# Transposes' halves signalled apart, residual additions tile by tile, low parts ahead of statistics

### Which function is being tuned?

```python
h = concat([cls_tok, patch_embedding(x)], axis=1)   # shifted patches, layer norm, matmul
h = h + attention(layernorm(h))                     # 12 heads of 16, relative bias
h = h + ffn(layernorm(h))                           # shared gated MLP + top 2 of 8 experts
def layernorm(x):                                   # eps 1e-5
    return (x - mean(x)) / sqrt(var(x) + eps)
def ffn(x):
    gates, idx = top_k(softmax(x @ router_w), 2)    # gates normalised to sum 1
    shared = silu(x @ ws_gate) * (x @ ws_up) @ ws_down
    routed = sum_e gate_e * (silu(x @ w_gate[e]) * (x @ w_up[e]) @ w_down[e])
    alpha  = sigmoid(x @ sg_w + sg_b)
    return alpha * shared + (1 - alpha) * routed
```

### What was edited?

- Each transpose of a first half now signals `p_ta`; the high part `XAh` of the front waits for the three first halves alone, `XB` for all six. The order of the front's transposes is changed, and the matmuls with unused results behind them are one instead of three.
- Residual additions and their statistics at the second norm go tile by tile; each tile waits for its own output projection, and the projections go to five banks of PSUM.
- At both norms VectorE computes the front's low parts ahead of the rear's variances; at the first also ahead of the rear's `bn_stats`, and `keys_third(1)` comes ahead of `rsqrt(2)`.
- The rear transposes of the second norm, which stood ahead of block `gu(2)`, stand between its gate and its up half.
- In the attention stage one low part of the feed-forward weights (features 128 to 191 of gate) is made in two halves, each behind a round of scores, the last low part is no longer between the last `normalise` and the residual additions, and one high part (`ffn_high(0, 2)`) goes ahead of the copies of the values.

```diff
         def attention_out(t):
-            c0 = D * (0, 1, 0, 0, 1)[t]
-            return PS[:, (3, 3, 4, 5, 5)[t], c0:c0 + D]
+            return PS[:, (3, 6, 4, 5, 7)[t], 0:D]
...
+            def front_transposes(n, banks):
+                transpose_first(n, banks[0], 0, 0)
+                transpose_first(n, banks[0], 1, 1)
+                transpose_last(n, banks[1], 0, 0)
+                transpose_first(n, banks[0], 2, 2)
+                transpose_last(n, banks[1], 1, 1)
+                transpose_last(n, banks[1], 2, 2)
+            def rear_transposes(n, bank):
+                for t in (3, 4):
+                    transpose_first(n, bank, t - 3, t)
+                    transpose_last(n, bank, t - 1, t)
+            front_transposes(0, (1, 2))
+            keep_warm(3, 1)
-            transposes(0, (1, 2, 1), range(3))
-            keep_warm(3, 3)
...
-            transposes(1, (0, 1, 2), (3, 4))
...
-                        gu(2 * f + half, FIRST if f == 1 and half == 1 else STEADY)
+                        if (f, half) == (1, 0):
+                            gu(2, STEADY[:5])
+                            rear_transposes(1, 2)
+                            gu(2, STEADY[5:])
+                        else:
+                            gu(2 * f + half, FIRST if f == 1 and half == 1 else STEADY)
...
-                act.wait_ge(S["p_t"], TILES * n + (3, 5)[part])
+                if part == 0:
+                    act.wait_ge(S["p_ta"], TILES * n + 3)
+                else:
+                    act.wait_ge(S["p_t"], TILES * n + 5)
                 A(XAh[:, cols], a, ACT.Copy, scale=SX).then_inc(S["a_hi"], 1)
+                if part == 0:
+                    act.wait_ge(S["p_t"], TILES * n + 3)
                 A(XB[:, cols], b, ACT.Copy, scale=SX).then_inc(S["a_hi"], 1)
...
             kq_high(7)
+            ffn_high(0, 2)
             for t in (3, 4, 5):
                 values_copy(t)
             exps(1)
-            ffn_high(0, 2)
...
-            residual(0, add_patches, (3, 4))
-            variances(2)
+            for t in (3, 4):
+                add_patches(t).then_inc(S["v_h"], 1)
             low_parts(0, (1, 2, 1), 0)
+            sums_of(0, (3, 4))
+            variances(2)
+            keys_third(1)
             rsqrt(2)
-            keys_third(1)
...
             ffn_low(0, 1)
+            up_low_half(0, 0)
             differences(2)
             normalise(0)
+            up_low_half(0, 1).then_inc(S["v_fw"], 1)
             differences(3)
-            ffn_low(0, 2)
+            ffn_low(0, 3)
             normalise(1)
             normalise(2)
-            for q in (3, 4):
+            for q in (4, 5):
                 ffn_low(0, q)
             def add_attention(t):
-                dve.wait_ge(S["p_wo"], (2, 2, 3, 5, 5)[t])
+                dve.wait_ge(S["p_wo"], t + 1)
...
             normalise(3)
-            ffn_low(0, 5)
-            residual(1, add_attention, (0, 1))
-            residual(1, add_attention, (2,))
+            for t in range(3):
+                residual(1, add_attention, (t,))
             variances(3)
...
             normed(1, range(3))
-            residual(1, add_attention, (3, 4))
+            for t in (3, 4):
+                residual(1, add_attention, (t,))
+            low_parts(1, (0, 1, 2), 0)
             variances(4)
-            low_parts(1, (0, 1, 2), 0)
             rsqrt(4)
             normed(1, (3, 4))
```

More of the change, by code:

```diff
@@ L229, in vit_kernel @@
         d_vr = [sem(f"d_vr{h}") for h in range(2)]
-        names = """p_sq p_mn p_st p_bw p_cp p_cc p_main p_bias p_t p_k p_q p_v p_s p_pt p_av p_ct p_wo p_r p_gt p_gu p_dn p_end
+        names = """p_sq p_mn p_st p_bw p_cp p_cc p_main p_bias p_ta p_t p_k p_q p_v p_s p_pt p_av p_ct p_wo p_r p_gt p_gu p_dn p_end
                    a_first a_xh a_xsq a_s0 a_bw a_sqr a_cs a_aw a_wh a_sqrt a_hi a_k a_q a_v a_exp a_pth a_chi a_dup a_sig a_gt
@@ L593, in _, with transpose_first, transpose_last @@
                 keep_warm(1, n)
[L595 to L603, removed]
-            transposes(0, (1, 2, 1), range(3))
-            keep_warm(3, 3)
+            def transpose_first(n, bank, c, t):
+                pe.wait_ge(S["v_hn"], TILES * n + t + 1)
+                nc.tensor.transpose(PS[:, bank, c * P:(c + 1) * P], hn[:, t, 0:P], ident).then_inc(S["p_ta"], 1)
+            def transpose_last(n, bank, c, t):
+                pe.wait_ge(S["a_dup"], TILES * n + t + 1)
+                nc.tensor.transpose(PS[:, bank, c * P:(c + 1) * P], hn[:, t, P:2 * P], ident).then_inc(S["p_t"], 1)
+            def front_transposes(n, banks):
[11 more added lines that the diff above has]
+            keep_warm(3, 1)
             def tokens_ready(n, half, k):
@@ L740, in wo @@
                 tok = slice(t * P, (t + 1) * P)
-                mm(attention_out(t), CA[:, tok], awst[:, 0, OC:OC + D], start=(t in (0, 2, 3)), stop=False,
+                mm(attention_out(t), CA[:, tok], awst[:, 0, OC:OC + D], start=True, stop=False,
                    skip_group_check=True)
@@ L758, in _ @@
             scores(0)
-            transposes(0, (1, 2, 1), (3, 4))
+            rear_transposes(0, 1)
             for t in range(3):
@@ L794, in _ @@
             wo(4)
-            transposes(1, (0, 1, 2), range(3))
+            front_transposes(1, (0, 1))
             def router():
@@ L829, in gu @@
                     last = mm(gate_up(i, m), w5[m][k], x5[k], start=(k == 0), stop=(k == 4))
-                if passes[-1][0] == 4:
+                if passes[-1] == (4, 1):
                     last.then_inc(S["p_gu"], 1)
@@ L1316, in ffn_low, with up_low_half @@
                                        op0=ALU.mult, op1=ALU.subtract).then_inc(S["v_fw"], 1)
+            def up_low_half(m, c):
+                _, _, Bw, _, _ = split(0)
+                part = (slice(64, P), m, slice(c * PC // 2, (c + 1) * PC // 2))
+                dve.wait_ge(S["a_fw"], 3 + m)
+                return V.scalar_tensor_tensor(out=Bw[part], in0=stages(0)[1][part], scalar=SW, in1=Bw[part],
+                                              op0=ALU.mult, op1=ALU.subtract)
             for k in range(3):
@@ L1366, in _, with sums_of @@
             bn = [0]
-            def residual(n, op, tiles):
+            def sums_of(n, tiles):
                 src = (h1, h2)[n]
-                for t in tiles:
-                    op(t).then_inc(S["v_h"], 1)
                 for t in tiles:
@@ L1376, in residual @@
                     bn[0] += 1
+            def residual(n, op, tiles):
+                for t in tiles:
+                    op(t).then_inc(S["v_h"], 1)
+                sums_of(n, tiles)
             def variances(k):
```

### What does the profiler show before the change?

How to read it: one execution, slowest core, us unless ns; L and a number is a source line. 1 busy time by engine, 2 the same in 40 slices (tenths; PEclk the granted TensorE clock), 3 DMA queues, 4 the chain that set the end, 5 groups by cost and what they waited for, 6 DMA issues and landing times.

```text
span 144.6 us, 3999 instructions
## 1 busy us (share of the span) xinstructions
PE 134.5 (93%) x1556; PEld 105.8 (73%) x1556; DVE 104.5 (72%) x268; ACT 86.2 (60%) x206; POOL 51.0 (35%) x72
## 2 busy tenths in 40 slices
PE   7868999999999989997799999999899999999991
PEld 2327679884676877985578888888788888888890
DVE  5599996899987978899876899849727324224453
ACT  0668859740578887792889778774444344344430
POOL 8148000600000000000016264785675676477330
PEclk9999999999999999999999999999999999999999
DMA  4999993079001243006995000468950000000004
GB/s 112 408 359 385 329 344 75 0 232 366 0 7 54 52 104 71 0 5 201 394 403 206 0 0 10 109 213 288 268 134 2 0 5 0 0 0 5 2 0 126
DMA packets 10580, 19.05 MB, mean 132 GB/s; under 512 B 2886, under 2 KB 6290, under 8 KB 10562
## 3 DMA queue, kind: packets, MB, share of 16 engines
q1 hardware_dynamic: 10218, 18.48, 38.7%
q10 hardware_dynamic: 344, 0.32, 0.8%
HBM read 17.84 MB, written 0.96 MB: 130 GB/s over the span
## 4 chain that ended last, share of the span: by engine, by line
PE 69%; DVE 13%; ACT 6%; DMA 5%; issue 3%; POOL 1%; SPq 1%; DVEq 0%; POOLq 0%
PE PS L829 28%; PE PS L859 13%; DMA xs<-in_x_inner_dram 5%; DVE we L1266 4%; PE PS L588 4%; PE PS L627 3%; PE PS L715 3%; PE PS L681 2%; PE PS L696 2%; DVE xhl L1244 2%; PE PS L671 1%; PE PS L507 1%; PE PS L570 1%; PE PS L603 1%; PE PS L509 1%
## 5 line engine op out<-in xcount | busy, mean ns | idle before, releaser
L1210 POOL TENSOR_TENSOR kq<-vhl,kq 128x296 f16<-128x296 f32 x35 | 29.2, 834 | 64.2 <-ACT kq L1117 64.2
L1580 DVE SCALAR_TENSOR_TENSOR vhl<-PS,vhl 128x296 f32<-128x296 f32 x36 | 16.7, 465 | 20.9 <-POOL vhl L1201 16.5
L1110 ACT ACTIVATE vhl<-PS 128x296 f32<-128x296 f32 x36 | 15.0, 415 | 25.4 <-PE PS L829 25.3
L1117 ACT ACTIVATE kq<-vhl 128x296 f16<-128x296 f32 x36 | 16.0, 445 | 3.3 <-DVE vhl L1580 3.2
L1201 POOL TENSOR_TENSOR vhl<-vhl,xs 128x296 f32<-128x296 f32 x14 | 11.4, 812 | 7.3 <-issue 6.5
L829 PE MATMUL PS<-XAh,slab 128*128 128x296 f16 x48 | 10.0, 289 | 0.4 <-DVE vhl L1580 0.4
L829 PE MATMUL PS<-XAh,piece 128*128 128x296 f16 x48 | 9.5, 289 | 0.7 <-ACT XAh L997 0.7
L829 PE MATMUL PS<-XAh,xsq 128*128 128x296 f16 x48 | 10.0, 289 | 0.0
L1266 DVE SCALAR_TENSOR_TENSOR we<-slab,gbs,we 128x192 f32<-128x192 f32 x24 | 8.9, 438 | 1.4 <-ACT we L918 1.4
L507 PE MATMUL PS<-whl,xhl 128*128 128x192 f16 (+1 forms) x40 | 9.9, 247 | 0.0
L509 PE MATMUL PS<-whl,xhl 128*128 128x192 f16 (+1 forms) x40 | 9.9, 246 | 0.0
(11 more groups left out here) (242 smaller groups left out, 363.8 us busy)
## 6 DMA issues: line engine op xcount, KB each, us to landing
slab<-in_w_inner_dram SPq DMA_DIRECT2D x3, 960.0 KB, 8.8
xs<-gate_rows_dram SPq DMA_DIRECT2D x8, 296.0 KB, 6.4
xs<-in_x_inner_dram SPq DMA_DIRECT2D x3, 592.0 KB, 9.8
stage<-in_f_a_dram SPq DMA_DIRECT2D x2, 768.0 KB, 4.7
stage<-in_f_b_dram SPq DMA_DIRECT2D x2, 768.0 KB, 6.4
stage<-gate_rows_dram SPq DMA_DIRECT2D x8, 148.0 KB, 5.6
stage<-in_f_d_dram SPq DMA_DIRECT2D x2, 576.0 KB, 7.1
xhl<-in_f_a_dram SPq DMA_DIRECT2D x1, 768.0 KB, 8.6
```

Source lines behind the costliest of these rows:

```text
L1110: A(silu[:, i % 2, :], gate_up(i, 0), ACT.Silu, scale=1.0 / XW).then_inc(S["a_silu"], 1)
L1117: A(ah[:, f % ABUF, half * HALF:(half + 1) * HALF], hf[:, i % 3, :], ACT.Copy).then_inc(S["a_ah"], 1)
L1210: G.tensor_tensor(al[:, f % ABUF, cols], hf[:, i % 3, :], ah[:, f % ABUF, cols], ALU.subtract).then_inc(S["g_al"], 1)
L1580: V.scalar_tensor_tensor(out=hf[:, i % 3, :], in0=gate_up(i, 1), scalar=SH / XW, in1=src[:, i % 2, :], op0=ALU.mult, op1=ALU.mult).then_in ...
```

### How fast was the old version?

| | before |
|---|---|
| median of 3 runs | 146.77 us (146.58 to 147.23) |
| profiled execution | 146.66 us, of which the span is 144.6 us |
| TensorE busy | 134.5 us, 93% of the span |
| VectorE busy | 104.5 us, 72% |
| ScalarE busy | 86.2 us, 60% |
| GpSimd busy | 51.0 us, 35% |
| chain that ended last | TensorE 69%, VectorE 13%, ScalarE 6%, DMA 5% |

### What happened to the run time?

New time over old: 0.9973, so close to no change.

The changed kernel took 146.59 us (median of 22 runs, 146.35 to 147.06), the kernel before 146.98 us in the same sessions (median of 22, 146.58 to 150.35). The ratio is 0.9973, 95% interval 0.9962 to 0.9985: 0.2 to 0.6 us faster, where 0.2% slower had been forecast. The profiled executions took 146.38 us after and 146.66 us before, with spans of 144.4 and 144.6 us.

What follows compares the result with a forecast made beforehand. Chains of dependent steps at both norms, each engine waiting for another, were taken as the bound. The second norm's 0.4 us delay less the first's 0.1 us gain gave 0.3 us lost: 146.77 + 0.3, stated as 147.0 us, range 146.1 to 147.9.

Steps and rivals of the forecast that it cites:

- a delay at the second norm would stay: Second norm: TensorE hardly pauses from 79 us on, so a delay there mostly remains to the end; no size given.
- First norm: First norm: first-half cast 0.2 us earlier, but reduction of the first scores only some 0.1 us earlier; 0.1 us gained.
- Statistics of the second norm: Second norm, front: tile 0 added as its matmuls end, taking some 0.13 us from the way to the statistics.
- Early cast of the first halves: Second norm, front: the cast at 70.02 us starts another 0.25 us earlier; first gate and up matmuls about 0.4 us earlier.
- The rear of the second norm: Second norm, tiles 3 and 4: low parts move root from 70.89 to about 71.95 us, copies from 73.25 to near 74.05.
- The next block: Feed-forward block after the one ending at 75.5 us: behind later casts and low parts, it ends 0.4 us later than before.
- The forecast's own way to the other side: Second norm: silu, copies and casts catch up within TensorE's next block, so the front's 0.5 us stays: 146.2 us.

### Why was the prediction wrong?

**The outcome and its main cause.** The change made the kernel 0.27% faster (0.4 us by the medians, 0.2 to 0.6 by the interval), where 0.3 us slower had been forecast. The one gain that could be isolated lies ahead of the second norm's statistics. The residual additions of tiles 0 to 2, one by one and with no low part of the weights in front of them, took the way from the last normalisation's reciprocal to the statistics from 3.64 to 3.51 us. With the first two tiles added as a pair again, and all else as changed, it was 3.64 us again, and the time 146.89 us beside 146.86 for the kernel before (ratio 0.9996, 0.9974 to 1.0019). Added one by one in the kernel before, with the low part left where it was, it was 3.63 us and the time did not move (ratio 1.0002, 0.9988 to 1.0016). So the two edits work only together. Another 0.04 us came at the first norm, in this pair of traces. All that the change does behind the second norm's front statistics, the subject of most of the forecast, sums to 0.02 us: from these statistics to feed-forward block 4 it took 10.67 us before and 10.65 after. From block 4 to the end it is 67.2 us in both, so the forecast was right that a delay at the second norm would stay.

**First norm, 0.1 us forecast: not told from nothing.** From the front's variances to the first scores' reduction it took 9.36 and 9.45 us in the two traced kernels with the old order, and 9.27 to 9.40 us (mean 9.32) in the six with the new one. The means differ by 0.08 us, but the two ranges touch, and which edit would bring it was not isolated.

**Statistics of the second norm, 0.13 us forecast: size right, reason incomplete.** It was put down to the additions alone; the low part moved out of the way was needed too, as above.

**Early cast of the first halves, 0.25 us forecast: right.** The stretch from the statistics to the first gate and up matmul went from 3.90 to 3.61 us, and that matmul, with what had been gained ahead, started 0.51 us earlier. The forecast rightly did not count this as a gain in the end. With the cast waiting for all transposes again the stretch was 3.90 us and the kernel's way to block 4 only 0.04 us longer; with the rear's variances put ahead of the low parts too, the cast made no difference (10.40 us in place of 10.41).

**The rear of the second norm: the step that failed, by the size of one term.** The forecast had the low parts push the root back, the table load onto the path, and TensorE into a wait for the copies. All three happened. It charged 0.8 us for it at the copies (73.25 to 74.05 us), and they started at 73.63, 0.38 later than before. This term turned the front's gain into a loss. Of the 0.42 us too much, 0.25 lie ahead of the root: 71.95 forecast, 71.70 measured. The forecast added 1.06 us to the root's old start and left out that VectorE comes to the rear earlier. These are its first rear addition and the aggregation of the rear's statistics in the kernel before:

```profile
69.23 0.61 DVE L1479 SCALAR_TENSOR_TENSOR h<-PS,h 128x192 f32<-128x192 f32 x2
...
70.40 0.25 DVE L1383 BATCH_NORM_AGGREGATE mv<-bst 128x2 f32<-128x6 f32 x2
```

In the changed kernel the first rear addition starts at 69.01 us, 0.22 earlier. From it to the root it took 2.69 us in place of 1.66, which is 1.03 more and close to the 1.06. But the low parts are only 0.78 of that: with the variances put back ahead of them it took 1.91 us. The other 0.25 us come with tiles 3 and 4 added and counted one by one, which the forecast put at nothing: from the first addition to the aggregation it took 1.17 us as a pair (the two lines) and 1.42 one by one with the variances put back (1.18 and 1.42 in two further traces with either order). No run changed this alone; it is read from the traces. So the 1.06 came near by luck. The last 0.17 us of the 0.42 lie behind the root: dummy activation, silu and copy start 0.11 and 0.30 us after one another while their durations are 0.20 and 0.40, so a sum of durations is too long. From root to copies it took 1.93 us.

**The next block, 0.4 us later forecast: wrong.** It was to be held up further by late casts and low parts. It ended at 76.29 us in place of 76.54, having taken 1.25 us without a wait; the low parts of the rear were started at 75.20 and 75.54 us, ahead of the matmuls that read them. Against the forecast it ended 0.65 us early: 0.46 of this it had at its start (75.04 us, 75.5 forecast), which goes with the copies, and the rest is the hold-up that did not come. The forecast's own way to the other side, that the front's 0.5 us stays whole, did not come about either: 0.24 us of it were left at the start of this block. (The forecast's sum, 146.77 + 0.3, is 147.07 and not 147.0 us; this changes nothing in the account.)

**What the low parts in front cost.** With the variances put back ahead of them the way to block 4 took 10.41 us in place of 10.65. This 0.24 us is what that reordering costs, in the traces; 146.47 us beside 146.86 for the kernel before (ratio 0.9977, 0.9948 to 1.0006) does not tell it from the changed kernel's own gain. The half block of matmuls ahead of the rear transposes is what keeps the cost small. With the transposes ahead of the whole block again, the way was 0.54 us longer and the kernel slower than before (147.29 beside 146.86 us, ratio 1.0020, 1.0001 to 1.0040).

**What stays open.** The stretches add up to 0.20 us gained (0.04 at the first norm, 0.01 in the attention, 0.13 ahead of the second norm's statistics, 0.02 behind them), and the spans differ by 0.2; the times differ by 0.39 us, with 0.2 as the low end of the interval. The rest is not explained by these traces, of which there is one for each kernel. The 0.24 us that the traces show for the variances put back are not seen in the times either. What the changed kernel would gain with tiles 3 and 4 added as a pair again was not run.

### What carries over to other kernels?

Two ways that meet again need to be timed to the meeting point. An earlier start of one (here 0.29 us by an earlier signal) is worth nothing while the other ends last, and the chain of waits of the changed kernel shows which one that is. Splitting a wait by tiles pays only if the waiting engine is free at the earlier time, so look at what stands in front of it in its own order. Where nothing is waited for, as with tiles 3 and 4 here, whose projections were done before VectorE came to them, the split only made VectorE's own chain longer (1.42 us in place of 1.17). And where a chain's delay is to be forecast, take the steps from start to start in the trace, not from a sum of durations.

### What did the runs show of the hardware?

A table load of ScalarE took 1.28 us, and the next activation started 1.30 us after the load did (71.92 to 73.22 us). The Trainium skill, page "ScalarE: Activation LUTs", section "What ACT_TABLE_LOAD costs", states about 1283 ns for the load and a drain of about 1380 ns with it, 2.66 us for a switch. This trace agrees on the load and does not show the drain: the root started 0.22 us ahead of the load, and root, load and the next activation together took from 71.70 to 73.42 us. By the page's sum the switch would have taken 2.66 us; here it was 1.30, and the measurement decides.

In the same stretch activations follow each other faster than they last: a silu of 0.40 us was followed by a copy 0.30 us after its start. The same page and section say that back-to-back ACTIVATEs overlap by about 93 ns, with which the 0.10 us here agrees.
